# Four 64x64 TensorE tiles at a time in a depthwise convolution, with stores on ScalarE's queue

**Trace summary.** The page is one execution under the profiler, slowest core; times in us unless marked ns, Lnnn a source line. Parts: engine busy times, 40 slices in busy tenths (PEclk is TensorE's granted clock), DMA queues, the critical chain, the costliest instruction groups (busy, mean ns, idle before and its releaser), DMA issues. The chain is left out here.

```text
span 3860.2 us, 47798 instructions
## 1 busy us (share of the span) xinstructions
PE 3348.4 (87%) x11093; PEld 1462.1 (38%) x11093; DVE 3111.4 (81%) x4521; ACT 2219.4 (57%) x3542; POOL 3046.7 (79%) x1670
## 2 busy tenths in 40 slices
PE   6999999899899998999899999999974699977776
PEld 1333333333333333333333333333331363446665
DVE  3999999999999999999999999999994302229996
ACT  4556666655655565666655665556641207866676
POOL 3999999999999998999999999999991000038995
PEclk8999999999999999999999999999997898989998
DMA  4666777766766676777766767667776662330001
GB/s 140 206 215 212 217 216 218 226 209 220 224 212 218 206 221 199 217 217 217 223 216 215 220 213 218 207 215 216 214 224 146 164 146 81 86 99 4 2 26 42
DMA packets 245460, 693.61 MB, mean 180 GB/s; under 512 B 119830, under 2 KB 120920, under 8 KB 193656
## 3 DMA queue, kind: packets, MB, share of 16 engines
q1 hardware_dynamic: 245208, 691.11, 59.7%
HBM read 648.73 MB, written 42.29 MB: 179 GB/s over the span
## 5 line engine op out<-in xcount | busy, mean ns | idle before, releaser
L905 POOL TENSOR_TENSOR m_c_sb<-m_hs,m_c_sb 128x1024 f32<-128x1024 f32 x768 | 1795.3, 2355 | 113.1 <-DVE m_hs L808 73.6
L492 PE MATMUL m_y_ps<-m_c_sb,m_ident 128*128 128x512 f32 x3072 | 1564.7, 616 | 0.0
L808 DVE TENSOR_TENSOR_SCAN m_hs<-m_da,m_carry,m_b_ps 128x512 f32<-128x512 f32 x896 | 1112.4, 1264 | 0.0
L492 PEld LDWEIGHTS m_y_ps<-m_c_sb,m_ident 128*128 128x128 f32 x3072 | 587.8, 197 | 700.9 <-issue 625.6
L808 DVE TENSOR_TENSOR_SCAN m_hs<-m_b_ps,m_carry,m_inflow 128x512 f32<-128x512 f32 x640 | 808.5, 1263 | 0.0
L874 POOL TENSOR_TENSOR m_inflow<-m_du,m_inflow 128x1024 f32<-128x1024 f32 x320 | 754.5, 2358 | 25.6 <-DMA m_inflow<-bc_rows 22.9
L677 ACT ACTIVATE m_b_ps<-m_delta,m_scan_w 128x512 f32<-128x512 f32 x640 | 437.2, 686 | 565.0 <-DVE m_hs L808 564.9
L793 DVE TENSOR_TENSOR m_b_ps<-m_du,m_b_ps 128x512 f32<-128x512 f32 x896 | 608.7, 679 | 145.9 <-PE m_b_ps L506 141.3
L677 ACT ACTIVATE m_da<-m_delta,m_scan_w 128x512 f32<-128x512 f32 x896 | 619.1, 708 | 1.4 <-DVE m_delta L740 0.2
L1877 POOL TENSOR_SCALAR t_hn<-t_tok,t_mv,t_r 128x96 f32<-128x96 f32 x256 | 181.8, 722 | 544.9 <-ACT t_r L1709 544.9
L506 PE MATMUL m_b_ps<-m_b_parts,m_sel 96*128 96x512 bf16 x896 | 351.6, 394 | 190.4 <-DVE m_hs L808 183.2
(11 more groups left out here) (179 smaller groups left out, 4003.4 us busy)
## 6 DMA issues: line engine op xcount, KB each, us to landing
m_c_sb<-bc_rows SPq DMA_DIRECT2D x256, 1024.0 KB, 4.7
m_c_sb<-bc_rows SPq DMA_DIRECT2D x256, 512.0 KB, 6.3
m_inflow<-bc_rows SPq DMA_DIRECT2D x192, 512.0 KB, 5.7
m_inflow<-bc_rows SPq DMA_DIRECT2D x256, 256.0 KB, 7.2
seq<-m_xr SPq DMA_DIRECT2D x32, 384.0 KB, 8.5
c_band<-band_dram SPq DMA_DIRECT2D x96, 112.0 KB, 3.2
m_xa<-in_x SPq DMA_DIRECT2D x16, 384.0 KB, 6.4
m_xr<-in_x SPq DMA_DIRECT2D x16, 384.0 KB, 5.7
```

The source lines that it names most:

```text
L492: last = mm(y_ps[:], ident[:], c_sb[:, QUAD * (q % C_RING) + slot, :], start=False, stop=(s == QUADS_T - 1 and slot == QUAD - 1))
L808: nc.vector.tensor_tensor_scan(hs[:, u % RING, :], factor, inflow_of, carry[:, u:u + 1], ALU.mult, ALU.add).then_inc(h_ready, 1)
L905: nc.gpsimd.tensor_tensor(c_sb[:, slot + i:slot + i + 2, :], hs[:, u % RING:u % RING + 2, :], c_sb[:, slot + i:slot + i + 2, :], ALU.mult) ...
```

**Timings so far.**

| what | value |
|---|---|
| median of 3 runs | 3862.71 us |
| the profiled execution's own time | 3861.94 us |
| its span in the trace | 3860.2 us |
| TensorE matmul busy, whole span | 3348.4 us (87%) |
| convolution's first and last matmul start | 3034.4 and 3178.0 us |
| TensorE's wait for the first rows, just ahead of it | 34.1 us |
| DMA of the whole span | 693.61 MB, 180 GB/s |

**Task.**

```python
def _L1_conv_ref(x, conv_w, conv_b, ln_g, ln_b, w1, b1, w2, b2, layer_scale):
    ...
    h = jax.lax.conv_general_dilated(x, conv_w, window_strides=(1, 1), padding=((3, 3), (3, 3)), dimension_numbers=('NCHW', 'OIHW', 'NCHW'), feature_group_count=dim)
    h = h + conv_b[None, :, None, None]
    ...
    return h + x
```

**Patch.** Two pairs, four channels, are now one step ("double"). For each horizontal offset the four matmuls run from the upper and the lower input partitions (r) to the upper and the lower output partitions (k), and channel 2k + r of the four goes from input half r to output half k; the results of input half r go to one PSUM buffer. A buffer so holds channels r and 2 + r of the four, the stores write one channel each (64 KB, 96 in place of 48 of 128 KB), and ScalarE's queue issues them after each of its evictions, for the step before. The band buffers go from six pairs to eight, and bands are loaded again two pairs at a time.

```diff
-T_RING = 6
+T_RING = 8
-STORE = 2
+DOUBLES = CPAIRS // 2
...
-        def evacuated(eng, pairs):
-            eng.wait_ge(S["evac_v"], BEGUN + (pairs + 1) // 2)
-            eng.wait_ge(S["evac_a"], BEGUN + pairs // 2)
+        def evacuated(eng, doubles):
+            eng.wait_ge(S["evac_v"], BEGUN + doubles)
+            eng.wait_ge(S["evac_a"], BEGUN + doubles)
...
-            def store_rows(p):
-                evacuated(sp, p + STORE)
-                for k in range(STORE):
-                    sp.dma_start(pair_rows(conv_dram, p + k, 1)[:, 0, :, :], rows[:, p + k, :, :]).then_inc(S["conv_stored"], 16)
...
-            for p in range(CPAIRS):
+            for q in range(DOUBLES):
                 for i in range(ROWS_AHEAD, len(ROW_GROUPS)):
-                    if p == sum(ROW_GROUPS[:i - 1]):
+                    if 2 * q == sum(ROW_GROUPS[:i - 1]):
                         load_rows(i)
-                if p + T_RING < CPAIRS:
-                    sp.wait_ge(S["conv_ready"], BEGUN + p + 1)
-                    load_band(p + T_RING)
-                if p % STORE == 0 and p >= STORE:
-                    store_rows(p - STORE)
-            store_rows(CPAIRS - STORE)
-            sp.wait_ge(S["conv_stored"], BEGUN + 16 * CPAIRS)
+                if 2 * q + T_RING < CPAIRS:
+                    sp.wait_ge(S["conv_ready"], BEGUN + q + 1)
+                    load_band(2 * q + T_RING)
+                    load_band(2 * q + T_RING + 1)
+            sp.wait_ge(S["conv_stored"], BEGUN + 16 * CH)
...
-            def convolve(p):
-                i = group_of_pair(p)
+            def convolve(q):
+                i = group_of_pair(2 * q)
                 pe.wait_ge(rows_in[i], BEGUN + 16 * ROW_GROUPS[i])
-                pe.wait_ge(band_in[p % T_RING], BEGUN + 32 * (p // T_RING + 1))
-                if p < CONV_RING:
+                for p in (2 * q, 2 * q + 1):
+                    pe.wait_ge(band_in[p % T_RING], BEGUN + 32 * (p // T_RING + 1))
+                if q < 2:
                     pe.wait_ge(S["fused_ready"], BEGUN + ALL)
                 else:
-                    evacuated(pe, p - CONV_RING + 1)
+                    evacuated(pe, q - 1)
...
-                    for half in (slice(0, HEIGHT), slice(HEIGHT, P)):
-                        last = mm(out[half, :, lo:hi], band[half, p % T_RING, dx, :], rows[half, p, :, lo + d:hi + d],
-                                  start=(n == 0), stop=(n == KSIZE - 1))
+                    for k in range(2):
+                        for r in range(2):
+                            last = mm(outs[r][halves[k], :, lo:hi], band[halves[r], (2 * q + k) % T_RING, dx, :],
+                                      rows[halves[r], 2 * q + k, :, lo + d:hi + d], start=(n == 0), stop=(n == KSIZE - 1))
...
+            def store_rows(q):
+                act.wait_ge(S["evac_v"], BEGUN + q + 1)
+                act.wait_ge(S["evac_a"], BEGUN + q + 1)
+                for i in range(2):
+                    for h in range(2):
+                        act.dma_start(conv_dram[:, 4 * q + 2 * h + i, :].rearrange("b (y w) -> y b w", w=WIDTH),
+                                      rows[h * HEIGHT:(h + 1) * HEIGHT, 2 * q + i, :, :]).then_inc(S["conv_stored"], 16)
+            for q in range(DOUBLES):
+                p = 2 * q + 1
+                act.wait_ge(S["conv_ready"], BEGUN + q + 1)
                 fn(rows[:, p, :, :].rearrange("p b w -> p (b w)"), wide_ps[:, p % CONV_RING, 0:BATCH * WIDTH], ACT.Identity,
                    bias=bias_rows[:, p:p + 1]).then_inc(S["evac_a"], 1)
+                if q:
+                    store_rows(q - 1)
+            store_rows(DOUBLES - 1)
```

More of the change, by code:

```diff
@@ L1168, in _ @@
                    start=True, stop=True).then_inc(S["fuse_ready"], 1)
-            def convolve(p):
-                i = group_of_pair(p)
+            def convolve(q):
+                i = group_of_pair(2 * q)
                 pe.wait_ge(rows_in[i], BEGUN + 16 * ROW_GROUPS[i])
-                pe.wait_ge(band_in[p % T_RING], BEGUN + 32 * (p // T_RING + 1))
-                if p < CONV_RING:
+                for p in (2 * q, 2 * q + 1):
+                    pe.wait_ge(band_in[p % T_RING], BEGUN + 32 * (p // T_RING + 1))
+                if q < 2:
                     pe.wait_ge(S["fused_ready"], BEGUN + ALL)
                 else:
-                    evacuated(pe, p - CONV_RING + 1)
-                out = wide_ps[:, p % CONV_RING, 0:BATCH * WIDTH].rearrange("p (b w) -> p b w", w=WIDTH)
+                    evacuated(pe, q - 1)
+                halves = (slice(0, HEIGHT), slice(HEIGHT, P))
+                outs = [wide_ps[:, (2 * q + r) % CONV_RING, 0:BATCH * WIDTH].rearrange("p (b w) -> p b w", w=WIDTH) for r in range(2)]
                 order = sorted(range(KSIZE), key=lambda dx: abs(dx - PAD))
@@ L1183, in convolve @@
                     lo, hi = max(0, -d), WIDTH - max(0, d)
-                    for half in (slice(0, HEIGHT), slice(HEIGHT, P)):
-                        last = mm(out[half, :, lo:hi], band[half, p % T_RING, dx, :], rows[half, p, :, lo + d:hi + d],
-                                  start=(n == 0), stop=(n == KSIZE - 1))
+                    for k in range(2):
+                        for r in range(2):
+                            last = mm(outs[r][halves[k], :, lo:hi], band[halves[r], (2 * q + k) % T_RING, dx, :],
+                                      rows[halves[r], 2 * q + k, :, lo + d:hi + d], start=(n == 0), stop=(n == KSIZE - 1))
                 last.then_inc(S["conv_ready"], 1)
-            for p in range(CPAIRS):
-                convolve(p)
+            for q in range(DOUBLES):
+                convolve(q)
             def mean(i):
@@ L1219, in fc2 @@
                 last.then_inc(S["fc2_ready"], 1)
-            evacuated(pe, CPAIRS)
+            evacuated(pe, DOUBLES)
             mean(0)
@@ L1259, in _ @@
             act.wait_ge(S["bias_spread"], BEGUN + 2)
-            for p in range(1, CPAIRS, 2):
-                act.wait_ge(S["conv_ready"], BEGUN + p + 1)
+            def store_rows(q):
[5 more added lines that the diff above has]
+                                      rows[h * HEIGHT:(h + 1) * HEIGHT, 2 * q + i, :, :]).then_inc(S["conv_stored"], 16)
+            for q in range(DOUBLES):
+                p = 2 * q + 1
+                act.wait_ge(S["conv_ready"], BEGUN + q + 1)
                 fn(rows[:, p, :, :].rearrange("p b w -> p (b w)"), wide_ps[:, p % CONV_RING, 0:BATCH * WIDTH], ACT.Identity,
                    bias=bias_rows[:, p:p + 1]).then_inc(S["evac_a"], 1)
+                if q:
+                    store_rows(q - 1)
+            store_rows(DOUBLES - 1)
             def square(i):
@@ L1315, in _ @@
             tt(out_b[:], V["c_b2"], V["c_layer_scale"], ALU.mult).then_inc(S["out_b_ready"], 1)
-            of_pair = bias_all[:].rearrange("p (q c) -> p c q", c=2)
+            of_slot = bias_all[:].rearrange("p (q h i) -> p h q i", h=2, i=2)
             for c2 in range(2):
                 lo = c2 * HEIGHT
-                nc.vector.tensor_copy(bias_rows[lo:lo + HEIGHT, :], of_pair[lo:lo + HEIGHT, c2, :]).then_inc(S["bias_spread"], 1)
+                nc.vector.tensor_copy(bias_rows[lo:lo + HEIGHT, :].rearrange("p (q i) -> p q i", i=2), of_slot[lo:lo + HEIGHT, c2, :, :]
+                                      ).then_inc(S["bias_spread"], 1)
             for h in range(HALVES):
@@ L1346, in _ @@
             dve.wait_ge(S["bias_spread"], BEGUN + 2)
-            for p in range(0, CPAIRS, 2):
-                dve.wait_ge(S["conv_ready"], BEGUN + p + 1)
+            for q in range(DOUBLES):
+                p = 2 * q
+                dve.wait_ge(S["conv_ready"], BEGUN + q + 1)
                 ts(rows[:, p, :, :].rearrange("p b w -> p (b w)"), wide_ps[:, p % CONV_RING, 0:BATCH * WIDTH],
```

**Predicted.** The prediction took the convolution, bound by TensorE at 144 us, to become DMA bound at about 108 us; with about 1 us given back at the end it saves 35 us of 3863, giving 3827 us, range 3803 to 3845.

**Effect.** The edit saved 0.88% of the run time.

The changed kernel takes 3833.70 us (median of 6 runs, 3822.75 to 3845.27) against 3865.89 us before (median of 6): ratio 0.9912, 95% interval 0.9888 to 0.9936, 25 to 43 us less. The execution in the trace took 3845.27 us, its span is 3843.5 us.

A forecast was written before the change was run, and what follows sets the result against it.

The forecast's parts named there:

- four tiles work at once: Depthwise convolution: four 64x64 tiles run where two ran, and tiles sharing input-side partitions also overlap.
- TensorE's share: Depthwise convolution: TensorE's busy time was expected to fall from 144 to about 72 us.
- The saving of the stage: Convolution stage: expected to last about 108 us, DMA bound, less the end's 1 us a saving of 35 us.
- DMA engines full: Convolution stage: 99 us of full DMA work, 113 us at a share of 0.88 or 104 at 0.95.
- SyncE's queue well below at 77 us: Convolution loads: 84 band loads at 0.63 us and 48 row loads at 0.51 us, 77 us, below the DMA time.
- ScalarE's queue: Convolution: 96 stores at 0.51 us and 24 evictions at 0.47 us make 60 us.
- Latency should be hidden: Convolution band loads: two extra band buffers keep four double steps of loads ahead, so load latency should not show.
- The end gives back: End of the convolution stage: about 1 us lost, as the last four stores are issued one after another.
- the forecast's 35 us for the whole: Whole kernel: a saving of 35 us of 3863, all from the convolution stage and its end.

**Why the prediction was right, and where its steps were not.**

- **The cause was as forecast: four tiles work at once.** The convolution's 1344 matmuls covered 143.9 us before and 84.0 us after. With only the output half put back to the input half, so that two of the four tiles are used and everything else of the change stays, they covered 144.3 us again and the kernel took 3867.72 us, 1.0012 of the time before (0.9996 to 1.0028). That is the main cause of the measured 0.9912 (0.9888 to 0.9936): the kernel went from 3865.89 to 3833.70 us. The Trainium skill, page TensorEngine Tiling (Array Packing), section Key Properties, says that different tiles can run matmuls and weight loads in parallel; the traces agree, 107 ns a matmul with two tiles and 54 ns with four when nothing is waited for.
- **TensorE's share was forecast as 72 us and was 84 us.** The 72 holds at full clock: with the band issues halved and their bytes cut to a seventh, four of the 24 steps took 12.01 us at a clock of 1.00. In the changed kernel the waits bring the granted clock to 0.87 over the stage, and four steps take 12.6 to 14.9 us.
- **The saving of the stage was right in size.** The forecast had 144 us become 108; from the first matmul to the next part's first load it went from 147.05 to 111.60 us, 35.4 us less.
- **What set the new length was half right.** The forecast said: DMA engines full, SyncE's queue well below at 77 us. The step that failed is the second. SyncE issued without a pause for 85 us, and in that time 76 band loads and 40 row loads, which the forecast's times put at 68 us: it took 0.75 to 0.81 us a band load where the forecast took 0.63, and 0.6 to 0.75 us a row load where it took 0.51. The forecast had added up medians, and the few long issues carry much of the sum; already before the change eight row loads took 4.25 to 5.63 us, 0.53 to 0.70 us each. (The 77 also count 84 band reloads, those of the ring of six; the larger ring leaves 80.) The two limits are nearly equal. With the band issues halved and the bytes kept, the stage took 107.2 us; with the bytes of the bands cut to a seventh and the issues kept, 105.8 us; with both, 87.4 us. The Trainium skill, page DMA: Bandwidth & Descriptors, section Issuing engines are not separate DMA queues, says that issuing from several engines saves only issue time, which is usually small beside the transfer. Moving the stores from SyncE's queue to ScalarE's gave nothing with two tiles (1.0012), and no run has four tiles with the stores back on SyncE's; but the issue time was not small here: with the number of issues left as it was, cutting the bytes gave 5.8 us, and cutting both gave 24.2 us.
- **ScalarE's queue was put too low.** The forecast had 60 us, with 0.51 us a store; a store took 0.64 us (median), which makes 96 stores and 24 evictions 73 us, no less than TensorE's 72 at full clock. In the kernel with the bytes of the bands cut TensorE waited 1.25 and 1.10 us for ScalarE's evictions. So a third limit stands close behind the two, and no run lifted it.
- **"Latency should be hidden" by the two extra band buffers did not come true.** TensorE waited 2.3 to 4.9 us after every four steps, since the bands of the next step are issued behind eight row loads. Whether a deeper ring, or row loads spread between the bands, would help was not tried; as long as SyncE issues without a pause, neither makes its work less.
- **A cost was missed.** The two more pairs of bands which the larger ring loads ahead stand in SyncE's queue ahead of the fusion's last two sequence loads. The fusion took 32.1 us before, 40.2 us after, 38.2 to 39.2 us in four other kernels with that order, and 32.6 us with those bands issued behind the sequence loads: 6 to 8 us. In the changed kernel 4.7 us of it are longer waiting, and 3.5 us are the 16 matmuls behind the wait, which took 10.57 us at a granted clock of 0.66 where they took 7.11 us at 1.00. This is shown by the stage in the traces, not by the medians.
- **The end gives back 3.8 us, not 1.** From the last eviction to the next part's first load it is 6.4 us instead of 2.65, because eight stores are issued one by one behind it, at 0.66 us each, not four.

Together: from the first fusion matmul to the next part's first load, 213.3 us before and 185.7 after, 27.6 us less, inside the 25 to 43 us that the ratio allows. That the forecast's 35 us for the whole came out near the measured 32 (medians) is in part luck, as a cost of 6 to 8 us was missed; what made up the difference can't be read from single traces, in which the unchanged Mamba stage alone differs by up to 15 us.

**What to carry to other kernels.**

When the engine that sets the pace gets twice as fast, size the next limits with the durations they have under load, and expect more than one: two limits of the same size hide each other, and cutting either one alone shows little (4.4 and 5.8 us here, where both gave 24.2), so cut both before a cause is dismissed. Take such durations as a whole block's time divided by its count, since a median leaves the long ones out. A larger ring is not free where its first loads share a queue with something needed sooner; put what is needed later behind it.

**What the runs showed of the hardware that was not expected.**

- While the DMA engines have room, a transfer's time in the issuing queue depends little on its size: a band load of 112 KB took 0.63 us to issue (median) in the kernel before, one of 16 KB 0.61 us (median) in the kernel whose band loads carry one of the seven offsets, and the first two of 224 KB 0.65 us each in the kernel whose band loads carry two bands. In that last kernel, whose DMA share was 1.17 in the middle, the median of the 224 KB loads was 1.17 us, and that of the row loads 0.64 us where it had been 0.51.
- A wait of a few microseconds costs TensorE twice: 16 fusion matmuls took 7.11 us after waits of 1.14 and 1.26 us, and 9.05 to 10.57 us after waits of 4.42 to 7.07 us in the five kernels that kept the order of the loads.
- ScalarE's stores of 64 KB took 0.64 us each to issue (median), more than SyncE's stores of 128 KB with 0.51 us; the first span 64 partitions, the second 128. SyncE's band loads, which span 64 partitions too, took 0.63 us, so the shape may make the difference and not the engine; that was not tried apart.
